# An eighth looked-up table and pair products packed in three blocks, in a recommendation tower

### What is the reference?

```python
# ids [512, 26]; tbl_f [1000 to 125000, 128]; r_dense_x [512, 128]
e = jnp.stack([tbl_0[ids[:, 0]], ..., tbl_25[ids[:, 25]]], axis=1)        # [512, 26, 128]
combined = jnp.concatenate([e, r_dense_x[:, None, :]], axis=1)            # 27 vectors a sample
interact = jnp.einsum('bfd,bgd->bfg', combined, combined)
z = interact[:, TRIU_I, TRIU_J]                                          # 351 pairs
h = jnp.concatenate([z, r_dense_x], axis=1)                               # 351 + 128 = 479
h = jnp.maximum(h @ W_top1 + b_top1, 0.0)                                 # 479 x 512
h = jnp.maximum(h @ W_top2 + b_top2, 0.0)                                 # 512 x 256
return h @ W_top3                                                         # 256 x 1
```

### What was edited?

`HOT` goes from 7 to 8, so 18 vectors are gathered, two from wide tables and sixteen from the joined one, in five chunks a tile. Five of the hot vectors are copied to a second slot of `xt` too, which fills 32 slots a sample, and the zeroing of the pads is gone. A matching places the 351 pairs in three blocks of 128 rows; the gram copies take columns in steps of four, and three predicated copies do the fold. Single semaphores for the weights of layer 1 replace a common one, and all of TensorE's order behind the lookups stands in one list.

```diff
-HOT = 7
+HOT = 8
-WIDE = 3
+WIDE = GATHERED % 4
-FOLDS = PER // 2
-FOLDED = PER - FOLDS
+PACKED = ((0, 5, 6), (1, 2), (3, 4))
+FOLDED = len(PACKED)
-GRAM_ROWS = (GROUP - 1) * ROWS + VECTORS
+TWICE = (FIRST_HOT + 1, FIRST_HOT + 3, FIRST_HOT + 5, FIRST_HOT + 7, FIRST_HOT + 2)
-CHUNK_STARTS = (*range(0, FIRST_HOT - 2, CHUNK), FIRST_HOT - 2, FIRST_HOT)
+CHUNK_STARTS = (*range(0, FIRST_HOT, CHUNK), FIRST_HOT)
-EARLY = CHUNKS + 2
-TRANSPOSES = ((0, 1, 2, 4, 4, 4), (0, 1, 2, 4, 6, 6))
+EARLY = HOT - 1
-TAIL = (("gram", 0), ("layer 3", 1), ("turn", 0), ("gram", 1), ("gram", 2), ("turn", 1), ("gram", 3), ("dense", 2),
-        ("turn", 2), ("gram", 4), ("pairs", 2), ("turn", 3), ("gram", 5), ("layer 2", 2), ("turn", 4), ("gram", 6),
-        ("layer 3", 2), ("gram", 7), ("dense", 3), ("pairs", 3), ("layer 2", 3), ("layer 3", 3))
+ORDER = (*(("turn", k) for k in range(EARLY, 7)),
+         ("turn", 7), ("gram", 0), ("dense", 0), ("gram", 1), ("gram", 2), ("turn", 8), ("gram", 3), ("turn", 9),
+         ("gram", 4), ("pairs", 0), ("turn", 10), ("gram", 5), ("layer 2", 0), ("turn", 11), ("gram", 6), ("layer 3", 0),
+         ("turn", 12), ("gram", 7), ("dense", 1), ("turn", 13), ("pairs", 1), ("turn", 14), ("layer 2", 1),
+         ("gram", 8), ("layer 3", 1), ("turn", 15), ("gram", 9), ("gram", 10), ("turn", 16), ("gram", 11), ("dense", 2),
+         ("turn", 17), ("gram", 12), ("pairs", 2), ("turn", 18), ("gram", 13), ("layer 2", 2), ("turn", 19), ("gram", 14),
+         ("layer 3", 2), ("gram", 15), ("dense", 3), ("pairs", 3), ("layer 2", 3), ("layer 3", 3))
...
         def move_hot(copy, i):
-            return copy(xt[:, :, FIRST_HOT + i], ps_m[:, i % 2, :])
+            s = FIRST_HOT + i
+            if s in TWICE:
+                other = VECTORS + TWICE.index(s)
+                return copy(xt[:, :, s:other + 1:other - s], ps_m[:, i % 2, :, None].broadcast_to([P, BATCH, 2]))
+            return copy(xt[:, :, s], ps_m[:, i % 2, :])
...
         def move_gram(copy, n, quads):
...
-                        "p k (g m) -> p k g m", g=GPB)[:, :, :, q * COLS + r * PER:q * COLS + (r + 1) * PER]
+                        "p k (g m) -> p k g m", g=GPB)[:, :, :, q * COLS + r:(q + 1) * COLS:QUADS]
...
-            pool.memset(xt[:, 0:BATCH // 2, VECTORS:ROWS], 0.0).then_inc(pads_zeroed, 1)
...
             def layer_1_pairs(t):
...
-                pe.wait_ge(z_dve, (t + 1) * UNITS)
-                pe.wait_ge(z_act, (t + 1) * UNITS)
-                for n in l1_order(t):
-                    for c in range(FOLDS, FOLDED):
-                        pairs(n, c)
+                if t == 0:
+                    pe.wait_ge(w1p_landed, 16)
                 pe.wait_ge(folded, (t + 1) * UNITS)
                 for n in l1_order(t):
-                    for c in range(FOLDS):
+                    for c in range(FOLDED):
                         last = pairs(n, c)
...
             def fold(n):
...
-                mask = second_sb[:, :, None, None].broadcast_to([P, FOLDS, QUADS, GPU])
-                dve.copy_predicated(samples[:, 0:FOLDS], mask, samples[:, FOLDED:PER]).then_inc(folded, 1)
+
+                def take(chunks, masks, others):
+                    mask = second_sb[:, masks, None, None].broadcast_to([P, masks.stop - masks.start, QUADS, GPU])
+                    return dve.copy_predicated(samples[:, chunks], mask, samples[:, others])
+
+                take(slice(0, 1), slice(0, 1), slice(5, 6)).then_inc(half_folded, 1)
+                take(slice(1, 4, 2), slice(2, 4), slice(2, 5, 2))
+                dve.wait_ge(half_folded, n + 1)
+                take(slice(0, 1), slice(1, 2), slice(6, 7)).then_inc(folded, 1)
...
                 look_up(i)
                 if i + 2 < HOT:
                     spread_ids(i + 2)
-                if i == 0:
+                if i == 1:
                     pe.wait_ge(ident_ready, 1)
-                if i < CHUNKS:
+                if i >= 1:
+                    transpose_chunk(i - 1)
```

More of the change, by code:

```diff
@@ L94, in pair_row, with vector_at, places_of_pairs, place @@
     return i * VECTORS - i * (i + 1) // 2 + j - i - 1
-def labels_of_slots():
-    labels, firsts, half = {}, 0, VECTORS // 2
-    for r in range(QUADS):
-        for c in range(FOLDS):
[L104 to L117, removed]
+def vector_at(position):
+    return position if position < VECTORS else TWICE[position - VECTORS]
+def places_of_pairs():
+    options = {}
+    for row in range(ROWS):
+        for column in range(COLS):
+            i, j = vector_at(row), vector_at(column)
+            if i != j:
+                c, r = divmod(column, QUADS)
+                chunk = [f for f in range(FOLDED) if c in PACKED[f]][0]
+                options.setdefault((min(i, j), max(i, j)), []).append((row, r, chunk, c))
+    taken = {}
+    def place(pair, seen):
+        for row, r, chunk, c in options[pair]:
+            spot = (row, r, chunk)
+            if spot not in seen:
+                seen.add(spot)
+                if spot not in taken or place(taken[spot][0], seen):
+                    taken[spot] = (pair, c)
+                    return True
+        return False
+    for pair in sorted(options):
+        assert place(pair, set())
+    return taken
 def slot_tables(row_counts):
@@ L152, in build @@
         z = sb("z", [P, 2, PER, P])
-        second_sb = sb("second_sb", [P, FOLDS], I32)
+        second_sb = sb("second_sb", [P, 4], I32)
         w1p_sb = sb("w1p_sb", [P, FOLDED, H1])
@@ L187, in build @@
         row_numbers_ready = sem("row_numbers_ready")
-        w1_landed = sem("w1_landed")
+        w1d_landed = sem("w1d_landed")
+        w1p_landed = sem("w1p_landed")
         w23_landed = sem("w23_landed")
@@ L199, in build @@
         ident_ready = sem("ident_ready")
-        pads_zeroed = sem("pads_zeroed")
-        z_zeroed = sem("z_zeroed")
+        half_folded = sem("half_folded")
         transposed = sem("transposed")
@@ L247, in move_gram @@
             for q in quads:
-                width = VECTORS if q == QUADS - 1 else ROWS
                 for r in range(QUADS):
-                    src = ps_g[ROWS * q:ROWS * q + width, n % 2, :, 0:GPB * GROUP * COLS].rearrange(
-                        "p k (g m) -> p k g m", g=GPB)[:, :, :, q * COLS + r * PER:q * COLS + (r + 1) * PER]
+                    src = ps_g[ROWS * q:ROWS * (q + 1), n % 2, :, 0:GPB * GROUP * COLS].rearrange(
+                        "p k (g m) -> p k g m", g=GPB)[:, :, :, q * COLS + r:(q + 1) * COLS:QUADS]
                     first = q * GROUPS + u * GPU
-                    dst = z[ROWS * r:ROWS * r + width, t % 2, :, first:first + GPU].rearrange("p c (k g) -> p k g c", k=UNIT_BANKS)
+                    dst = z[ROWS * r:ROWS * (r + 1), t % 2, :, first:first + GPU].rearrange("p c (k g) -> p k g c", k=UNIT_BANKS)
                     last = copy(dst, src)
@@ L278, in build @@
         l3_row = ps_m[0:1, 0, BANK - P:BANK]
[L280 to L286, removed]
         block = ctx.enter_context(nc.Block())
@@ L308, in _ @@
             sp.dma_start(second_sb[:], second).then_inc(second_landed, 16)
-            sp.dma_start(w1d_sb[:], w1_dense).then_inc(w1_landed, 16)
+            sp.dma_start(w1d_sb[:], w1_dense).then_inc(w1d_landed, 16)
             sp.dma_start(dense_sb[:], dense_t).then_inc(dense_t_landed, 16)
-            sp.dma_start(w1p_sb[:], w1_pairs).then_inc(w1_landed, 16)
+            sp.dma_start(w1p_sb[:], w1_pairs).then_inc(w1p_landed, 16)
             sp.dma_start(w2_sb[:], w2.rearrange("(k p) n -> p k n", p=P)).then_inc(w23_landed, 16)
@@ L434, in gram @@
                 t, u = divmod(n, UNITS)
-                if u == 0 and t % (TILES // 2) == 0:
-                    pe.wait_ge(pads_zeroed, 1 + t // (TILES // 2))
                 if n == 0:
@@ L451, in gram @@
                     at = (g % GPB) * GROUP * COLS
-                    last = pe.matmul(ps_g[0:GRAM_ROWS, n % 2, g // GPB, at:at + GROUP * COLS],
-                                     vectors[:, b * ROWS:b * ROWS + GRAM_ROWS], xt[:, b:b + GROUP, 0:COLS], start=True, stop=True)
+                    last = pe.matmul(ps_g[:, n % 2, g // GPB, at:at + GROUP * COLS],
+                                     vectors[:, b * ROWS:b * ROWS + P], xt[:, b:b + GROUP, 0:COLS], start=True, stop=True)
                 last.then_inc(gram_done, 1)
@@ L458, in layer_1_dense @@
                 if t == 0:
-                    pe.wait_ge(w1_landed, 32)
+                    pe.wait_ge(w1d_landed, 16)
                     pe.wait_ge(dense_t_landed, 16)
@@ L470, in pairs @@
                 def pairs(n, c):
-                    return pe.matmul(l1_block(t, n), w1p_sb[:, c, n * P:(n + 1) * P], z[:, t % 2, c, :],
-                                     start=False, stop=(c == FOLDS - 1), skip_group_check=True)
-                pe.wait_ge(z_dve, (t + 1) * UNITS)
-                pe.wait_ge(z_act, (t + 1) * UNITS)
-                for n in l1_order(t):
-                    for c in range(FOLDS, FOLDED):
```

(48 more changed lines are left out.)

### What does the profiler show before the change?

How to read it: one execution, slowest core, us unless ns; L and a number is a source line. 1 busy time by engine, 2 the same in 40 slices (tenths; PEclk the granted TensorE clock), 3 DMA queues, 4 the chain that set the end, 5 groups by cost and what they waited for, 6 DMA issues and landing times.

```text
span 118.4 us, 2479 instructions
## 1 busy us (share of the span) xinstructions
PE 103.8 (88%) x724; PEld 92.0 (78%) x724; DVE 81.2 (69%) x199; ACT 77.7 (66%) x196; POOL 76.2 (64%) x82
## 2 busy tenths in 40 slices
PE   5989999978999799475999990999998999997892
PEld 5958887857886598364998980999897999985890
DVE  6499999999997229978304998221499993779311
ACT  5499999998997339955045996104579864769031
POOL 6877777878777776777777777777767765000000
PEclk9999999999999999999999999589999999999999
DMA  3996565373999221221211211212212222000000
GB/s 53 270 210 181 119 201 188 79 217 108 263 407 297 59 71 46 61 60 46 67 45 54 60 52 46 67 46 51 67 48 55 58 57 65 3 0 0 6 0 1
DMA packets 6104, 11.20 MB, mean 95 GB/s; under 512 B 2342, under 2 KB 3623, under 8 KB 5962
## 3 DMA queue, kind: packets, MB, share of 16 engines
q1 hardware_dynamic: 3676, 6.10, 18.0%
q0 software_dynamic: 2400, 4.92, 15.9%
q10 hardware_dynamic: 14, 0.01, 0.1%
HBM read 11.02 MB, written 0.00 MB: 93 GB/s over the span
## 4 chain that ended last, share of the span: by engine, by line
POOL 46%; PE 27%; issue 15%; DVE 8%; DMA 2%; ACT 0%; POOLq 0%
POOL rows L343 37%; PE ps_m L472 9%; POOL rows L348 8%; PE ps_g L452 7%; DVE z L254 7%; PE ps_m L495 5%; PE ps_t L429 2%; PE ps_m L465 2%; DMA rows<-streamed_table_dram,row_numbers 2%; PE ps_t L472 2%; POOL xt L335 1%; DVE xt L237 1%; DVE y L572 0%; DVE z L567 0%; PE ps_m L403 0%
## 5 line engine op out<-in xcount | busy, mean ns | idle before, releaser
L343 POOL DMA_INDIRECT rows<-streamed_table_dram,row_numbers x48 | 48.1, 1001 | 14.6 <-issue 14.6
L254 DVE COPY z<-ps_g 32x56 f32<-32x56 f32 x128 | 32.7, 255 | 15.4 <-PE ps_g L452 13.8
L254 ACT COPY z<-ps_g 32x56 f32<-32x56 f32 (+1 forms) x128 | 32.9, 257 | 10.2 <-PE ps_g L452 8.5
L452 PE MATMUL ps_g<-xt 128*123 128x112 f32 x256 | 30.1, 272 | 0.7 <-DVE z L254 0.7
L452 PEld LDWEIGHTS ps_g<-xt 128*123 128x123 f32 x256 | 28.6, 187 | 1.7 <-DVE z L254 1.2
L592 DVE TENSOR_TENSOR onehot<-ps_g,codes_sb 125x1024 fp32r<-125x1024 f32 (+1 forms) x14 | 20.2, 1480 | 1.6 <-PE ps_g L377 1.6
L429 PE MATMUL ps_t<-ident,rows 128*128 128x128 f32 x80 | 12.8, 278 | 8.8 <-DMA rows<-streamed_table_dram,row_numbers 8.8
L429 PEld LDWEIGHTS ps_t<-ident,rows 128*128 128x128 f32 x80 | 9.2, 141 | 11.5 <-DMA rows<-streamed_table_dram,row_numbers 10.5
L361 POOL DMA_INDIRECT rows<-streamed_table_dram,row_numbers x15 | 14.2, 946 | 4.6 <-issue 4.6
L395 PE MATMUL ps_m<-onehot,hi 125*128 125x512 f32 x56 | 15.2, 411 | 0.4 <-ACT hi L660 0.3
L472 PE MATMUL ps_m<-z,w1p_sb 128*128 128x128 f32 x112 | 14.4, 288 | 0.8 <-DVE z L254 0.8
(11 more groups left out here) (42 smaller groups left out, 86.9 us busy)
## 6 DMA issues: line engine op xcount, KB each, us to landing
table<-tbl_dram SPq DMA_DIRECT2D x7, 448.0 KB
rows<-streamed_table_dram SPq DMA_DIRECT2D x128, 0.5 KB
w1p_sb<-w_pairs_dram SPq DMA_DIRECT2D x1, 1024.0 KB
rows<-streamed_table_dram,row_numbers POOLq DMA_INDIRECT x63, 2.5
w_sb<-w_dram SPq DMA_DIRECT2D x1, 512.0 KB
table<-tbl_dram SPq DMA_DIRECT2D x7, 52.0 KB
rows<-r_dense_x_dram SPq DMA_DIRECT2D x1, 256.0 KB, 5.8
w1d_sb<-w_dense_dram SPq DMA_DIRECT2D x1, 256.0 KB
```

What stands on the lines that cost most here:

```text
L254: last = copy(dst, src)
L343: pool.indirect_dma_start(out=rows[:, t, f, :], out_offset=None, in_=streamed_table, in_offset=bass.IndirectOffsetOnAxis(ap=row_numbers[:, ...
L452: last = pe.matmul(ps_g[0:GRAM_ROWS, n % 2, g // GPB, at:at + GROUP * COLS], vectors[:, b * ROWS:b * ROWS + GRAM_ROWS], xt[:, b:b + GROUP, ...
```

### How long did it take before?

| | before |
|---|---|
| median of 3 runs (lowest to highest) | 119.72 us (119.14 to 119.88) |
| the profiled execution: its time, its span | 120.22 us, 118.4 us |
| TensorE busy (matmul) | 103.8 us, 88% |
| VectorE busy | 81.2 us, 69% |
| ScalarE busy | 77.7 us, 66% |
| GpSimd busy | 76.2 us, 64% |
| mean granted clock of TensorE | 0.986 |

### What happened to the run time?

New time over old: 1.047, so slower.

| | before | after |
|---|---|---|
| median (lowest to highest) | 119.59 us (119.14 to 119.88), 4 runs | 124.96 us (124.7 to 125.88), 4 runs |
| ratio, 95% interval | | 1.047 (1.040 to 1.053) |
| profiled execution, its span | 120.22 us, 118.4 us | 124.85 us, 122.8 us |
| busy: TensorE, VectorE, ScalarE, GpSimd | 103.8, 81.2, 77.7, 76.2 us | 106.1, 89.8, 82.8, 69.8 us |

The account below looks back on a forecast made before the run. The last unit's transposes, waiting for SyncE's last single rows, were taken to set the end: 119.7 us + 4.5 for their later start - 0.5 gained behind them = 123.7 us, 8 in 10 between 121.0 and 126.2.

Parts of the forecast that it names:

- SyncE's queue ahead of the last unit: SyncE's 128 single rows wait behind the eighth table's issue; last one issued near 105.1 us, before at 98.86.
- the double copies: VectorE writes hot vectors 1 and 3 twice before the sixth `lo` subtraction: 1.2 us together.
- the landing of the last row: From the last single row's issue to its arrival: 2.2 us, estimated from a gather's 2.57 us.
- the gain at the end: Last tile, behind the last transposes: fewer pair products, starting behind three predicated copies instead of beside one; 0.5 us gained.
- The last single rows set the end: The last unit's transposes, grams and layers need the last 128 rows, which SyncE fetches singly, about 0.5 us each.
- TensorE has some 9 us of slack: TensorE ahead of the last unit, by a count of its products: some 9 us of slack.
- 5 to 8 us of later start: The lookup of the eighth hot vector adds 5 to 8 us before TensorE's first gram.
- The last transposes start 4.5 us later: TensorE's last unit: transposes start at 107.3 us instead of 102.76, waiting for SyncE's last single row.
- the end of the sixth subtraction: The eighth table must wait for the sixth `lo` subtraction, ended at 32.40 us before; SyncE's queue behind moves by 5.0 us.
- If the re-strided gram copies are slower: Copies out of the gram banks: if slower, the time gets worse than forecast; no size or chance of its own.
- The expected gains: Mostly off the path: GpSimd issues 71 gathers instead of 75, 5 us less; TensorE saves near 0.9 us a tile.
- The saved pair products of the first three tiles: TensorE loses 4 of 16 products a tile, near 0.9 us; three of four savings fall into time waiting for SyncE.

### Why was the prediction right?

The forecast was 123.7 us, with a range from 121.0 to 126.2; measured were 124.96 us. Its direction holds, and so does its path, SyncE's queue ahead of the last unit. Three terms of its sum were mis-sized: the double copies, the landing of the last row and the gain at the end. That the first two cancelled was luck.

**The main cause is the eighth looked-up table, through what stands behind it.** With seven tables and all else of the change kept, the kernel took 119.12 us, and with eight 124.96 us. The eighth table delays two chains that meet at the last unit's transposes. One is SyncE's queue: the loading of the eighth table waits until a buffer is free, and everything behind it waits too, the 128 single rows of the last slot among it; they started at 41.70 us instead of 34.41. The other is TensorE: its first gram started at 49.44 us instead of 41.88. By itself the table costs little here: with eight tables, but the last slot's rows fetched by one more gather of GpSimd and no vector copied twice (the pairs placed there left out), the kernel took 119.56 us, where the kernel before took 120.16 us on the same chip.

**"The last single rows set the end": right for the changed kernel, but narrowly.** TensorE was ready for the last transposes at 105.33 us and waited 1.92 us. With these rows fetched by one more gather the kernel took 121.68 us, and at equal clock the difference was 2.2 us. In the kernel before the single rows did not set the end: TensorE went into the same transposes at 102.76 without waiting. Holding back SyncE's queue there by 8.2 us moved them by 5.3 us, so the queue had 2.9 us of slack, and it made the kernel 7.4 us slower, part of it at a lower clock. For the start of the last transposes, 4.5 us late in the changed kernel, SyncE's chain accounts by itself for nearly all (7.3 us of later issues less 2.9 of slack); TensorE's alone would have made them 2.6 us late (105.33 against 102.76). The two overlap, so mending the longer one gives back little.

**"TensorE has some 9 us of slack", set against 5 to 8 us of later start: the comparison holds, the count does not show why.** The first gram was 7.6 us late, and 1.92 us were left, where 9 less 5 to 8 leaves 1 to 4. But the 9 us were counted from TensorE's products. From its first gram to the last transposes there were 57.8 us in the changed kernel, and its products took 50.3 us of them; start, length and busy time are the first columns of this windows row:

```profile
49.44:107.25 57.81, 50.29 (x417) 48.03 (x418) 41.01 (x169) 35.63 (x129) 33.25 (x36) 0.97 0.15 44
```

Of the 7.5 us between them only the 1.92 us were free. TensorE waited 2.5 us for the fold ahead of pair products, 2.4 us before the first gram of the second tile for a copy that ScalarE makes only after its gram copies, and 0.7 us for copies of earlier grams. Behind the wait of 2.4 us the gram took 3.58 us instead of 2.01, mostly at half clock:

```profile
61.54 3.58 PE L458 MATMUL ps_g<-xt 128*128 128x112 f32 x16 [2.35 <-ACT xt L251]
```

What took up the later start was mainly the 6.9 us that TensorE had spent waiting for gathers in the kernel before, and did not in the changed one.

**"The last transposes start 4.5 us later": measured 107.25 against 102.76 us, also 4.5, but by two errors that cancel.** The first is the end of the sixth subtraction, from which SyncE goes on: double copies were counted at 1.2 us ahead of it, and it ended 2.5 us later. With the second slots left out it ended 1.8 us earlier, so the double copies are 1.8 us of this; a double copy took 1.88 to 2.03 us on VectorE, where a single one takes 1.08. The other 0.7 us come with the rest of the change, at a place to which the forecast gave nothing, and no run tells of what they are made. SyncE's single rows thus started 7.3 us later and not 6.2. The landing of the last row was mis-sized the other way: 2.2 us were counted, and from the end of the last issue to the transposes that waited for it there are 1.05 to 1.07 us in four kernels. The Trainium skill, "DMA: Bandwidth & Descriptors", section "Anatomy of one DMA — SWDGE (gpsimd) path", gives about 2.0 us of fixed cost for a DMA of GpSimd's; the 2.57 us of a gather in the trace before lie some 0.6 us above it. SyncE's single rows are another path, and for them the trace's bound of 1.05 us decides.

**"0.5 us gained behind the last transposes": mis-sized, about 0.1 us.** From the last transposes to the store of the output there were 14.09 us before (102.76 to 116.85) and 13.98 after (107.25 to 121.23). The twelve products instead of sixteen save their time, but none of them can start beside the folds any more, and the three predicated copies take 0.42 us where one took 0.25. This is 0.4 of the 1.3 us by which the forecast was too low. Another 0.5 us is that the sum put a shift read from one execution of 120.22 us onto a median of 119.7 us: from profiled execution to profiled execution the kernel became 4.6 us slower, and by the medians 5.4.

**"If the re-strided gram copies are slower": they were not.** 128 of them on VectorE took 255 ns each before and 258 ns after.

The expected gains went mostly to places off the path: GpSimd's last gather was issued 6.3 us earlier, at 92.43 us, and nothing waited for it. The saved pair products of the first three tiles, near 0.9 us each, brought TensorE earlier to the last unit, where it then stood waiting for 1.92 us. Packing and order were not at fault: with seven tables they gained 0.3 to 1.2% on the kernel before.

What stays open: in the changed kernel with gathered rows half of the executions ran without a stretch at half clock, and in the changed kernel itself none of four did. No run tells whether that is the rows' doing or chance.

### What carries over to other kernels?

In these kernels SyncE issues its transfers in the order of the program, so a load that waits for a buffer delays everything behind it; look for what hangs on the last instruction of such a queue before lengthening the loop ahead of it. When a change delays two chains that meet, price both, with their waits and not by busy time alone: taking away the longer one gave back 2.2 us at equal clock. Leaving out the double copies moved TensorE's start by 3.0 us but SyncE's rows by only 1.6, and only 1.6 us reached the last transposes; with the rows gathered as well it gave the full 3 us. A gain ahead of the last products can also be lost to the clock behind it: those 1.6 us were, in the profiled execution, though what lowered the clock is not shown.

### What did the runs show of the hardware?

A copy of 512 elements a partition from PSUM to places 128 bytes apart took 1.08 us on VectorE, but 0.69 us where four neighbours lie together; written to two places each it took 1.9 to 2.0 us, on VectorE and on ScalarE. Duplicating by a broadcast read costs nearly a second copy here.

The granted clock fell to 0.50 behind some waits, and not behind others of the same length: a wait of 2.35 us was followed by a gram of 3.58 us in the changed kernel, and by one of 2.01 us where the last rows were gathered. It stayed at 1.00 behind waits of 1.92 and 3.20 us for the single rows, and fell behind one of 5.05 us, but also, in two kernels, behind one of 1.55 us for the fold. One such stretch costs 1.5 to 1.8 us of span. The Trainium skill, "TensorE: Matmul & The Clock Gate", section "What's actually happening", has the clock at two levels only, 1.2 and 2.4 GHz; the trace agrees, as the stretches that lie wholly in one state show 0.50 or 1.00.

Issues of single rows cost SyncE 0.504 us each (64.50 us for 128), with and without GpSimd at work beside them.
